# A graph attention layer on one core: store, comparison, masks and maxima in new orders, and six unread matmuls per edge tile

### What is the reference?

```python
h = jnp.maximum(_layernorm(x, axis=-1), 0.0)
src = jnp.concatenate([edge_index[0], sl]); dst = jnp.concatenate([edge_index[1], sl])   # sl: self loops
xp = (h @ W).reshape(n, H, HD)
a_src = jnp.einsum('nhd,hd->nh', xp, att_src)
a_dst = jnp.einsum('nhd,hd->nh', xp, att_dst)
e = jax.nn.leaky_relu(a_src[src] + a_dst[dst], 0.2)
m = jax.ops.segment_max(e, dst, num_segments=n)
ex = jnp.exp(e - m[dst])
denom = jax.ops.segment_sum(ex, dst, num_segments=n)
alpha = ex / (denom[dst] + 1e-16)
out = jax.ops.segment_sum(alpha[:, :, None] * xp[src], dst, num_segments=n)
r = out.reshape(n, D) + bias + h
hn = (r - mean(r)) / jnp.sqrt(var(r) + 1e-05) * ln_g + ln_b
return x + jax.nn.relu(hn @ W1 + b1) @ W2 + b2
```

### What was edited?

In the node stage the mask tile has two buffers, and so has its semaphore. The three comparisons are spread over three steps and move behind the rest of the VectorE step, the transposes and flag matmuls move behind the tile's large matmuls on TensorE, and the mask store is issued three steps later and the row stores two steps earlier. In the edge stage ScalarE makes the masks one step earlier and ahead of the turned scores, VectorE takes maxima and scores behind the state work, and TensorE runs six matmuls per tile into a bank (`pK`) that nothing reads.

```diff
-            mk = sb("mk", [P, 3, 4, P], BF16, st)
+            mk = sb("mk", [P, 2, 3, 4, P], BF16, st)
 # node stage, SyncE
-                    a, g, o = at(0), at(2), at(10)
+                    a, g, o = at(0), at(5), at(8)
 # node stage, VectorE: behind the rest of the step
-                    g0, g1, g2 = at(0), at(1), at(2)
+                    g0, g2 = at(0), at(5)
+                    for l in range(3):
+                        g1 = at(2 + l)
+                        if g1.live and g1.slot(4) == 0:
...
+                            ins = nc.vector.tensor_tensor(mk[:, k, l], pR[:], own, ALU.is_equal)
+                            if l == 2:
+                                ins.then_inc(compared, 4)
...
 # node stage, TensorE: both blocks now stand behind the matmuls of m
-                    g0, g2 = at(0), at(2)
+                    g0, g2 = at(1), at(6)
 # edge stage, ScalarE: order c, u, z, v becomes c, z, v, u
-                    c, u, v, z = at(12), at(5), at(11), at(11)
+                    c, u, v, z = at(12), at(5), at(10), at(11)
 # edge stage, TensorE, between state_linked and the matmuls into pF
+                        for _ in range(6):
+                            nc.tensor.matmul(pK[:].rearrange("p (t n) -> p t n", t=4), identb[:], identb[:].rearrange("p (t n) -> p t n", t=1).broadcast_to([P, 4, P]), start=True, stop=True)
                         if c.after(2):
                             pe.wait_ge(kept_made, c.n - 1)
 # edge stage, VectorE: order c (first part), b, u, maxima, z, c (second part)
 # becomes c (first part), b, z, c (second part), maxima, u
```

More of the change, by code:

```diff
@@ L314, in gat_kernel @@
             met = sem("met", st)
-            mask_out = sem("mask_out", st)
+            mask_out = [sem(f"mask_out{k}", st) for k in range(2)]
             bulk = sem("bulk", st)
             block = st.enter_context(nc.Block())
-            DEPTH = 10
+            DEPTH = 8
             @block.sync
@@ L330, in step @@
                     if g.live and g.slot(4) == 0:
+                        k = g.slot(8) // 4
                         sp.wait_ge(compared, g.n + 4)
                         own_wait(sp)
-                        sp.dma_start(mask_rows[:, bass.ds(g.n * (3 * P), 12 * P)], mk[:].rearrange("p l t n -> p (l t n)")).then_inc(mask_out, 16)
+                        sp.dma_start(mask_rows[:, bass.ds(g.n * (3 * P), 12 * P)], mk[:, k].rearrange("p l t n -> p (l t n)")).then_inc(mask_out[k], 16)
                     if o.live:
@@ L345, in _ @@
                     sp.wait_ge(rows_out[k], 32 * (NC // 4))
-                sp.wait_ge(mask_out, 4 * C)
+                sp.wait_ge(mask_out[0], 16 * ((C // 4 + 1) // 2))
+                sp.wait_ge(mask_out[1], 16 * (C // 8))
             @block.vector
@@ L389, in step @@
                         nc.vector.scalar_tensor_tensor(ev[:, k, :, DX + H:RW], self_raw[:, j], SLOPE, self_raw[:, j], ALU.mult, ALU.max).then_inc(self_scored, 1)
+                    for l in range(3):
+                        g1 = at(2 + l)
+                        if g1.live and g1.slot(4) == 0:
+                            k = g1.slot(8) // 4
+                            if l == 0:
+                                dve.wait_ge(d_turned, g1.n + 4)
+                                if g1.after(8):
+                                    dve.wait_ge(mask_out[k], 2 * (g1.n - 4 * k))
+                                    dve.wait_ge(flagged, g1.n - 4)
+                                    dve.wait_ge(met, g1.n - 4)
+                            own = dnear[:, 2 - l:6 - l].rearrange("p (t n) -> p t n", n=1).broadcast_to([P, 4, P])
+                            ins = nc.vector.tensor_tensor(mk[:, k, l], pR[:], own, ALU.is_equal)
+                            if l == 2:
+                                ins.then_inc(compared, 4)
+                    if g2.live and g2.slot(4) == 0:
+                        dve.wait_ge(compared, g2.n + 4)
+                        own_wait(dve)
+                        nc.vector.tensor_reduce(meets[:, bass.ds(g2.n, 4)], mk[:, g2.slot(8) // 4, 1], AX_X, ALU.add).then_inc(met, 4)
                     if g0.live and g0.slot(4) == 0:
@@ L396, in step @@
                         nc.vector.tensor_copy(dnear[:], d_value[:, bass.ds(g0.n, 6)]).then_inc(near_ready, 4)
[L397 to L410, removed]
                 pipeline(dve, step, NC, DEPTH, 8)
@@ L502, in step @@
                             ins.then_inc(h_turned, 1)
[L503 to L516, removed]
                     if m.live:
@@ L528, in step @@
                             ins.then_inc(times_w, 1)
+                    if g0.live and g0.slot(4) == 0:
+                        pe.wait_ge(near_ready, g0.n + 4)
+                        if g0.after(4):
+                            pe.wait_ge(compared, g0.n)
+                        for t in range(4):
+                            ins = nc.tensor.transpose(pR[:, t], dnear[:, 2 + t:3 + t].broadcast_to([P, P]), ident[:])
+                        ins.then_inc(d_turned, 4)
+                    if g2.live and g2.slot(4) == 0:
+                        pe.wait_ge(compared, g2.n + 4)
+                        for t in range(4):
+                            nc.tensor.matmul(pL[:, bass.ds(g2.n + t, 1)], mk[:, g2.slot(8) // 4, 0, t], power_col[:], start=True, stop=True)
+                            for l in (1, 2):
+                                ins = nc.tensor.matmul(pL[:, bass.ds(g2.n + (256 + t), 1)], mk[:, g2.slot(8) // 4, l, t], ones_col[:], start=(l == 1), stop=(l == 2))
+                        ins.then_inc(flagged, 4)
                 pipeline(pe, step, NC, DEPTH, 8)
@@ L687, in step @@
                         nc.scalar.activation(mix[:, j, 2:4], pair[:, j], ACT.Exp).then_inc(faded, 1)
[L688 to L695, removed]
                     if z.live and z.slot(4) == 0:
@@ L713, in step @@
                             nc.scalar.activation(m32[:, j, 2], mks[:, k // 4, 2, k % 4], ACT.Copy, scale=carry[:, bass.ds(v.n, 1), 1]).then_inc(masks_ready, 1)
+                    if u.live and u.slot(4) == 0:
+                        k = u.slot(16) // 4
+                        act.wait_ge(s_turned, u.n + 4)
+                        if u.after(8):
+                            act.wait_ge(spread_out, u.n - 4)
+                        nc.scalar.activation(sT[:, k % 2], pE[0:A2], ACT.Copy).then_inc(sT_ready, 4)
+                        act.wait_ge(mask_in[k], (u.n - 4 * k) + 16)
+                        nc.scalar.activation(apart[:, k % 2], mks[:, k, 0].rearrange("p t n -> p (t n)"), ACT.Copy, bias=-FAR, scale=FAR).then_inc(apart_ready, 4)
                 pipeline(act, step, C, DEPTH, 16)
@@ L803, in step @@
                         nc.vector.tensor_tensor(new[:, k, 0:D], kept[:, j], pV[:, 0:D], ALU.add).then_inc(new_made, 1)
[L804 to L824, removed]
                     if z.live and z.slot(4) == 0:
@@ L852, in step @@
                         nc.vector.tensor_tensor(per_head(kept[:, j]), per_head(pF[j][:, 0:D]), widened(gain[:, j, 0]), ALU.mult).then_inc(kept_made, 1)
+                    for i in range(4):
+                        q = at(7 + i)
+                        if q.live and q.slot(4) == 0:
+                            s = q.slot(16)
+                            dve.wait_ge(spread_out, q.n + i + 1)
+                            nc.vector.tensor_reduce(stt[:, s:s + 4, 2, 2 * i:2 * i + 2].rearrange("p t h -> p h t"), pG[:], AX_X, ALU.max).then_inc(largest, 1)
+                    if u.live and u.slot(4) == 0:
+                        s = u.slot(16)
+                        S0 = SCORE * u.n
+                        k = u.slot(8)
+                        for i in range(4):
+                            dve.wait_ge(x_landed[k + i], 4 * (u.n - k) + 32)
+                        nc.vector.tensor_tensor(raw[:], xg[:, s:s + 4, 0:H], ag[:, s:s + 4], ALU.add).then_inc(scored, 4)
+                        dve.wait_ge(scored, S0 + 4)
+                        nc.vector.scalar_tensor_tensor(score[:, s:s + 4], raw[:], SLOPE, raw[:], ALU.mult, ALU.max).then_inc(scored, 4)
+                        dve.wait_ge(scored, S0 + 8)
+                        if u.after(4):
+                            dve.wait_ge(s_turned, u.n)
+                        nc.vector.tensor_copy(score_parts[:, :, 0:H], score[:, s:s + 4]).then_inc(scored, 4)
+                        dve.wait_ge(scored, S0 + 12)
+                        nc.vector.tensor_tensor(score_parts[:, :, H:A2], score[:, s:s + 4], score_parts[:, :, 0:H].bitcast(F32), ALU.subtract).then_inc(scored, 4)
                 pipeline(dve, step, C, DEPTH, 16)
```

### What does the profiler show before the change?

The page is one execution under the profiler, slowest core; times in us unless marked ns, Lnnn a source line. Parts: engine busy times, 40 slices in busy tenths (PEclk is TensorE's granted clock), DMA queues, the critical chain, the costliest instruction groups (busy, mean ns, idle before and its releaser), DMA issues. The chain is left out here.

```text
span 5052.4 us, 82158 instructions
## 1 busy us (share of the span) xinstructions
PE 4414.6 (87%) x20572; PEld 3275.9 (65%) x20572; DVE 2636.4 (52%) x8372; ACT 2392.8 (47%) x5441; POOL 2265.2 (45%) x2471
## 2 busy tenths in 40 slices
PE   6888888888888886888888888885999999999999
PEld 5666666666666664555455554553787877777777
DVE  4344343444344443544444444454777777777776
ACT  4444444444444442211111121122788888888885
POOL 1111111111111112545555555554878787878784
PEclk8777777777777776756666666665999999999999
DMA  4554445554455544222222222222555555555553
GB/s 149 186 173 165 165 165 183 183 184 165 165 173 195 181 165 147 74 66 69 66 69 67 70 66 66 70 67 95 201 205 207 203 208 202 208 201 209 201 209 123
DMA packets 446117, 753.83 MB, mean 149 GB/s; under 512 B 36762, under 2 KB 339228, under 8 KB 445980
## 3 DMA queue, kind: packets, MB, share of 16 engines
q1 hardware_dynamic: 411484, 669.69, 38.7%
q0 software_dynamic: 34496, 82.74, 5.9%
HBM read 384.33 MB, written 367.97 MB: 149 GB/s over the span
## 5 line engine op out<-in xcount | busy, mean ns | idle before, releaser
L525 PE MATMUL p<-wx,hT 128*128 128x272 f32 x4704 | 1064.5, 378 | 195.7 <-ACT ev L469 195.7
L525 PEld LDWEIGHTS p<-wx,hT 128*128 128x128 f32 x4704 | 864.2, 255 | 298.7 <-ACT ev L469 179.7
L450 POOL TENSOR_TENSOR norm<-ven,half 128x4 f32<-128x4 f32 x196 | 202.4, 1033 | 1455.2 <-issue 1314.3
L376 DVE TENSOR_TENSOR hT<-pt,hT 128x512 fp32r<-128x512 f32 x392 | 256.3, 688 | 1062.9 <-ACT hT L478 1062.5
L469 ACT ACTIVATE ev<-p 128x272 f32<-128x272 f32 x784 | 287.0, 397 | 951.8 <-PE p L527 562.8
L1079 PE MATMUL p<-nT,w1p 128*128 128x512 f32 x2352 | 636.0, 406 | 5.8 <-DVE uT L943 5.8
L1067 PE MATMUL p<-w2p,uT 128*128 128x256 f32 x4704 | 598.9, 283 | 0.9 <-DVE y L973 0.9
L1067 PEld LDWEIGHTS p<-w2p,uT 128*128 128x128 f32 x4704 | 564.2, 189 | 1.5 <-issue 1.5
L996 POOL TENSOR_TENSOR r<-hs_,msg 128x1024 f32<-128x1024 f32 x196 | 469.4, 2395 | 116.5 <-issue 75.0
L1079 PEld LDWEIGHTS p<-nT,w1p 128*128 128x128 f32 x2352 | 414.4, 189 | 125.5 <-issue 54.3
L999 POOL TENSOR_TENSOR xb<-xs_,b2b 128x1024 f32<-128x1024 f32 x196 | 465.0, 2373 | 0.0
(11 more groups left out here) (145 smaller groups left out, 7310.3 us busy)
## 6 DMA issues: line engine op xcount, KB each, us to landing
xp_rows<-ev SPq DMA_DIRECT2D x196, 544.0 KB, 6.5
state_rows<-ev SPq DMA_DIRECT2D x196, 544.0 KB, 6.8
xs<-in_x SPq DMA_DIRECT2D x196, 512.0 KB, 7.4
xs_<-in_x SPq DMA_DIRECT2D x196, 512.0 KB, 3.3
msg<-state_rows SPq DMA_DIRECT2D x196, 512.0 KB, 5.1
out<-y SPq DMA_DIRECT2D x196, 512.0 KB, 3.2
mask_rows<-mk SPq DMA_DIRECT2D x49, 384.0 KB, 2.4
mks<-mask_rows SPq DMA_DIRECT2D x49, 384.0 KB, 3.4
```

What stands on the lines that cost most here:

```text
L525: nc.tensor.matmul(p1[:, q, 0:DX], hT[d][:, j, c, q * P:(q + 1) * P], wx[e][:, c], start=(n == 0 and c == 0), stop=False)
```

### How fast was the old version?

| | before |
|---|---|
| median time | 5030.54 us |
| profiled execution, its own time / span | 5054.22 us / 5052.4 us |
| busy: TensorE / VectorE / ScalarE / GpSimd | 87% / 52% / 47% / 45% |
| granted TensorE clock, 500 to 1500 us (node stage) | 0.72 and 0.73 |
| granted TensorE clock, 2150 to 3350 us (edge stage) | 0.63 to 0.65 |
| granted TensorE clock, 4000 us to the end (last stage) | 1.00 |
| moved by DMA, the same three stretches | 169 and 179, 67 to 68, 187 to 204 GB/s |

### What was predicted before the run?

It took transfers to hold a node tile near 7.6 us, and the loop through TensorE to leave an edge tile at 7.5 us. 5030 - 450 - 40 = 4540 us, range 4270 to 4800.

### Faster or slower?

Run time went down by 9.8%.

| | before | after |
|---|---|---|
| median time | 5030.74 us (5024.69 to 5041.42, 4 runs) | 4538.77 us (4536.85 to 4542.05, 4 runs) |
| ratio after / before | | 0.9021, 95% interval 0.9004 to 0.9037 |
| span of the profiled execution | 5052.4 us | 4540.2 us |
| busy: TensorE / VectorE / ScalarE / GpSimd | 87% / 52% / 47% / 45% | 89% / 58% / 52% / 50% |
| node stage, to the first gather's index copy | 1966.1 us | 1234.8 us (-731.3) |

The three differences sum to -512.2 us, the difference of the spans; between the medians it is 492 us, as the profiled execution of the kernel before took 5054.22 us. So 10% faster is the sum of a large gain and a loss: the node stage runs in 63% of its time, and the edge stage takes 14% longer.

A forecast was written before the change was run, and what follows sets the result against it.

The forecast's parts named there:

- 450 us from the node stage: Node stage: a tile goes from about 9.9 us to nearer 7.6 us, saving about 450 us over 196 tiles.
- 40 us from the edge stage: Edge stage: a tile goes from 7.7 us to 7.5 us, a saving of 40 us.
- That mechanism: Node stage: mask store blocks row stores, ScalarE waits 7.68 us, TensorE starves; without this, most idle time goes, clock rises.
- the size of its bound: Node stage: transfers, at 1.74 MB a tile, hold a tile nearer 7.6 us, above TensorE's about 6.5 us.
- The edge term: Edge stage: earlier masks help, later maxima and unread matmuls lengthen TensorE's loop; 7.5 us a tile, saving 40 us.
- The earlier masks: Edge stage: masks made earlier remove most of VectorE's waits for TensorE's state matmuls, 347.5 us of 1100.
- The maxima now stand behind `kept`: Edge stage: the next spread matmuls start later, lengthening the loop through TensorE; no separate size given.
- The six unread matmuls: Edge stage: they stand before the matmuls into `pF` and lengthen TensorE's loop; fewer gaps may lift its clock; no separate size.
- strongest way to the other side: Edge clock stays low, unread matmuls and later maxima make a tile 10.5 us (+550), node gives 450: 5130 us; slower 0.06.

### Why was the prediction right in sum, and wrong in both its terms?

The measured 4538.77 us stands beside the forecast 4540 us, but not for the forecast's reasons: it expected 450 us from the node stage and 40 us from the edge stage, and the profiles show -731 us and +219 us. The two errors cancel, so that the forecast met the time to 1 us is luck.

The main cause of the 10% is the node stage. With the new order of the node stage alone and the old edge stage the kernel took 4323.03 us, 0.860 of before, and the node stage of the profiled execution went from 1966.1 to 1233.9 us. Two waits stood in it. SyncE issued nothing for 25 us of every 40, because the mask store stood in its queue ahead of row stores that were long ready; ScalarE then waited 7.7 us for a free buffer, and TensorE for ScalarE. With the row stores alone issued two steps earlier, one number, the stage fell by 427 us. TensorE also stood 2.6 us in every four tiles ahead of its matmuls, waiting for VectorE's copy of the destinations; with only the transposes of those destinations put back in front, in the kernel after, the stage grew again by 338 us. And behind each wait TensorE's matmuls ran at a low clock: before, the granted clock was 0.50 for 10.2 us behind ScalarE's stall (1003.3 to 1013.5 us), and 1.00 for 1.6 us and then 0.51 for 9.9 us behind the wait for the copy (1022.7 to 1034.3 us). With both waits gone TensorE is busy the whole time at a clock of 1.00. That mechanism was forecast: the blocked queue, the starved TensorE, the transposes in front, the clock.

The step that failed in the node stage is the size of its bound. The forecast held that the transfers, 1.74 MB a tile, would keep a tile near 7.6 us, that is 229 GB/s; no row of the kernel before gives that rate. Instead TensorE set the pace: it was busy for 500 of 500 us, four tiles took about 24.2 us from one mask store to the next, 6.1 us a tile (the forecast had added up 6.5 us for TensorE), and DMA moved 287 GB/s beside it. So the stage gained 731 us over 196 tiles, 3.7 us a tile and not 2.3. The trace of the kernel before held a sign of this: its 169 to 179 GB/s were the mean of bursts and standstills, as two of its windows show (length, busy time of each engine, clock, DMA share, GB/s).

```profile
1000.00:1016.50 16.50, 13.20 (x51) 10.76 (x51) 6.21 (x21) 8.78 (x21) 1.40 (x3) 0.59 1.06 360
...
1020.00:1034.50 14.50, 11.88 (x49) 9.61 (x48) 5.35 (x20) 6.99 (x15) 1.40 (x3) 0.66 0.00 0
```

With the stores spread evenly they also landed sooner, in 3.4 and 4.8 us (6.5 and 6.8 before). The Trainium skill, "DMA: Bandwidth & Descriptors", Specifications, gives about 358 GB/s as the HBM limit of a core; the 287 GB/s of the kernel after lie below it, and the 360 GB/s of the burst lie at it.

The edge term was wrong in its direction. It weighed three things, and the runs separate them.

- The earlier masks were expected to take away most of VectorE's waits for TensorE. With the masks earlier and VectorE's scores later, and neither of the other two edits, the edge stage took 1399.6 us against 1538.5 us with its old order, -139 us. VectorE's waits for TensorE's state matmuls fell from 347.5 us of 1100 to 206.9 us of 1200, so about to half, which is less than the forecast's "most". That the masks and not the later scores did it is likely from the trace, where TensorE's own wait for the masks is gone, but not shown by a run.
- The maxima now stand behind `kept`, VectorE's last product of a tile's state update. The forecast named this as lengthening the loop through TensorE but gave it no price of its own, and this is the step that failed here. Their 1.22 us stands in series with the state update, and the next matmuls that spread the scores, which wait for them, hold up everything that TensorE does for the next tile. That costs 367 us, the lower clock that comes with it included: the edge stage takes 1766.5 us with the late maxima and 1399.6 us with early ones, both without the unread matmuls (381 us with them: 1756.3 and 1375.1). This alone is more than the edge stage's net loss.
- The six unread matmuls were counted as lengthening the loop, with a possible gain by the clock; the two nearly cancel. Without them the kernel took 4554.28 us, with them 4538.77 us; with the maxima put back 4176.44 and 4157.3 us. They stand in the loop for some 2.7 us a tile where the clock is low (the six in the trace of the kernel after), 1.5 us where it is full, and with them the clock of the edge stage is 0.81 in place of 0.58.

Added up in this order, -139 + 367 - 10 = +218 us, the measured loss.

The forecast's strongest way to the other side, a low edge clock with late maxima and unread matmuls, put +550 us on the edge stage. Of that the late maxima came true, the stage lost 219 us and not 550, and its clock rose; it was outweighed by a node stage that gave 281 us more than assumed.

### What carries over to other kernels?

An engine that issues transfers in program order holds ready stores behind a wait for something else: put the store whose data comes latest last, or at the step where its wait is over anyway. Before moving a piece to the end of an engine's step, follow who waits for it: a piece off the path (the maxima) became part of it once the engine that reuses its buffer had all its next work behind that wait. And a wait of TensorE can cost more than its length when the clock is low behind it: here 3.2 us of waiting cost 6.9 us in every four tiles. But raising the clock with work that nothing reads paid next to nothing here (15.5 and 19 us), as that work stands in the same queue.

### What did the runs show of the hardware that was not expected?

- A rate that DMA shows in a stalled stage is no ceiling: the same loads and stores went at 169 to 179 GB/s before, as the mean of bursts (360 GB/s for 16.5 us) and standstills (nothing for 14.5 us), and at a steady 287 GB/s, a busy share of 0.87, after; the row stores landed in 3.4 and 4.8 us in place of 6.5 and 6.8.
- After 3.2 us in which TensorE did nothing, behind a stretch of full work at a clock of 1.00, the granted clock was 0.51 for the next 6.8 us of unbroken work, and then 1.00 again (the kernel after with the transposes in front). The Trainium skill, "TensorE: Matmul & The Clock Gate", Part 1, says that a gate passes half or all of the clock pulses, by how busy the engine has been; the two levels seen here, 1.2 and 2.4 GHz, agree.
- Six unread bf16 matmuls a tile raised the edge stage's clock from 0.58 to 0.81 (0.71 to 0.92 with the maxima put back), and the time fell by only 15.5 and 19 us between the medians: the six take 2.72 us at the low clock and 1.46 us at the full one.
